# Gathers of 124 rows instead of 128 in a two-layer graph kernel

## The diff under test

A tile holds 124 edges. Gather, add (its destination), ReLU and the matmuls of the segment sum touch partitions 0 to 123 only; the last four partitions of every loaded tile hold copies. The ring has 6 buffers, a group 992 edges, and there are 204 groups in 34 turns; of the last turn group 201 holds 5 tiles and groups 202 and 203 issue one gather each. The one-hot builds, the loads and the matmuls into `z_ps` keep 128 partitions.

```diff
-RING = 7
-TURNS = -(-E // (GROUP * RING))
+ROWS = 124
+GROUP_EDGES = ROWS * TILES
+RING = 6
+TURNS = -(-E // (GROUP_EDGES * RING))
...
-LAST_EDGES = E - (GROUPS - 1) * GROUP
-LAST_TILES = -(-LAST_EDGES // P)
+FULL_GROUPS = E // GROUP_EDGES
+LAST_TILES = -(-(E - FULL_GROUPS * GROUP_EDGES) // ROWS)
...
-STEPS = 5
+STEPS = 6
...
                     pool.indirect_dma_start(
-                        out=gat[:, u, j * D:(j + 1) * D], out_offset=None, in_=table[:, :],
-                        in_offset=bass.IndirectOffsetOnAxis(ap=idx[:, u, j:j + 1], axis=0),
+                        out=gat[0:ROWS, u, j * D:(j + 1) * D], out_offset=None, in_=table[:, :],
+                        in_offset=bass.IndirectOffsetOnAxis(ap=idx[0:ROWS, u, j:j + 1], axis=0),
                     ).then_inc(gathered[u], 16 if j + 1 < tiles else 16 * (TILES + 1 - tiles))
...
-                for u in range(RING - 1):
-                    gather_group(table, m, u, TILES)
-
-                gather_group(table, m, RING - 1, LAST_TILES)
+                for u in range(RING):
+                    group = (TURNS - 1) * RING + u
+                    gather_group(table, m, u, TILES if group < FULL_GROUPS else LAST_TILES if group == FULL_GROUPS else 1)
...
-                act.activation(msg[:, u, :, 0:D], gat[:, u, :].rearrange("p (j d) -> p j d", d=D),
+                act.activation(msg[0:ROWS, u, :, 0:D], gat[0:ROWS, u, :].rearrange("p (j d) -> p j d", d=D),
...
-                    mm = pe.matmul(sum_ps[u % 2][0:rows, 0:WIN], msg[:, u, j, 0:rows], hot[:, u, j, :],
+                    mm = pe.matmul(sum_ps[u % 2][0:rows, 0:WIN], msg[0:ROWS, u, j, 0:rows], hot[0:ROWS, u, j, :],
...
-                    dve.tensor_tensor(gat[:, u, :], z_ps[u % 2][:], gat[:, u, :], ALU.add).then_inc(added[u], 1)
+                    dve.tensor_tensor(gat[0:ROWS, u, :], z_ps[u % 2][0:ROWS], gat[0:ROWS, u, :], ALU.add).then_inc(added[u], 1)
```

More of the change, by code:

```diff
@@ L51 @@
 ZERO_COLS = 790
-STEPS = 5
-assert HALF <= P and N < N_PAD and COLS % ZERO_COLS == 0 and TURNS < 2 ** STEPS and BATCHES <= WIN
+STEPS = 6
+assert GROUPS == 2 * HALF and HALF <= P and FULL_GROUPS >= GROUPS - RING and N < N_PAD and COLS % ZERO_COLS == 0 and TURNS < 2 ** STEPS and BATCHES <= WIN
 def last_user(u, m):
@@ L775, in edges_padded @@
     def edges_padded(a, value=0):
-        a = padded(a, E_PAD, value)
-        last = a[-GROUP:].reshape(TILES, P, *a.shape[1:])
-        a[-GROUP:] = last.swapaxes(0, 1).reshape(GROUP, *a.shape[1:])
-        return a
+        a = padded(a, GROUPS * GROUP_EDGES, value).reshape(GROUPS, ROWS, TILES, *a.shape[1:])
+        a[FULL_GROUPS] = a[FULL_GROUPS].reshape(TILES, ROWS, *a.shape[3:]).swapaxes(0, 1)
+        a = np.concatenate([a] + [a[:, ROWS - 1:]] * (P - ROWS), axis=1)
+        return np.ascontiguousarray(a).reshape(E_PAD, *a.shape[3:])
     def edge_rows(a, value=0):
```

## The computation

```python
# layer 0
msg = relu(x[src] + edge_attr)
agg = segment_sum(msg, dst)
x = layernorm(x + relu(((1 + eps) * x + agg) @ W.T + b))
# layer 1
h = x
m = relu(concat([h[src], h[dst], e], axis=1) @ W1 + b1) @ W2 + b2
x = layernorm(x + segment_sum(m, dst))
```

## Baseline

| | before |
|---|---|
| time of the profiled execution | 3988.05 us |
| its span | 3986.2 us |
| GpSimd (POOL) busy | 2952.1 us, 74% |
| TensorE matmul (PE) busy | 2041.6 us, 51% |
| VectorE (DVE) busy | 887.8 us, 22% |
| ScalarE (ACT) busy | 818.3 us, 21% |
| chain that ended last | POOL 62%, issue 22%, PE 5%, DMA 3% |
| mean granted TensorE clock | 0.617 |
| HBM traffic | 65 GB/s over the span |

### Its profile

One profiled execution on the slowest core, in us unless ns is written; L12 is line 12 of the kernel. 1 busy time (PEld: TensorE's weight loads), 2 busy tenths in 40 slices (PEclk: granted clock), 3 DMA queues, 4 the chain that ended last, 5 costly groups with the idle time before them and its releaser, 6 DMA issues.

```text
span 3986.2 us, 40689 instructions
## 1 busy us (share of the span) xinstructions
PE 2041.6 (51%) x10593; PEld 1713.1 (43%) x10594; DVE 887.8 (22%) x1904; ACT 818.3 (21%) x925; POOL 2952.1 (74%) x3134
## 2 busy tenths in 40 slices
PE   2544444444444444445455555654655555565565
PEld 1323333333333333333355555654545555465454
DVE  2212122122212221222212121222122122212222
ACT  0101011011101110111133232332323333322232
POOL 6777777777777777777577777777777777777775
PEclk9666666666666666566555566565655655655565
DMA  8222222222222222222132222222322322222232
GB/s 139 66 53 62 53 62 62 55 60 62 59 56 62 62 62 53 62 57 67 30 82 69 69 73 69 73 69 69 78 69 69 78 71 72 69 73 73 63 79 55
DMA packets 269079, 265.99 MB, mean 67 GB/s; under 512 B 161939, under 2 KB 172691, under 8 KB 269067
## 3 DMA queue, kind: packets, MB, share of 16 engines
q0 software_dynamic: 100032, 102.63, 13.3%
q1 hardware_dynamic: 128968, 135.74, 12.0%
q10 hardware_dynamic: 40067, 27.49, 2.9%
HBM read 246.21 MB, written 12.87 MB: 65 GB/s over the span
## 4 chain that ended last, share of the span: by engine, by line
POOL 62%; issue 22%; PE 5%; DMA 3%; DVE 2%; ACT 2%; ACTq 2%; DVEq 1%; POOLq 1%; SPq 0%
POOL gat L360 62%; PE z_ps L562 2%; PE sum_ps L501 1%; PE z_ps L508 1%; DMA idx<-in_src 1%; ACTq L397 1%; DMA gat<-A_dram,idx 1%; DMA sum<-zeros 1%; DVE hT L758 1%; ACT L454 1%; ACT attr L454 0%; ACT attr L457 0%; DVE x_b L689 0%; DVE stats L676 0%; POOLq L264 0%
## 5 line engine op out<-in xcount | busy, mean ns | idle before, releaser
L360 POOL DMA_INDIRECT gat<-A_dram,idx x1563 | 1474.8, 944 | 524.0 <-issue 500.9
L360 POOL DMA_INDIRECT gat<-in_x,idx x1563 | 1476.3, 945 | 488.2 <-issue 475.7
L501 PE MATMUL sum_ps<-hot,msg 128*64 128x96 f32 (+1 forms) x6272 | 1009.8, 347 | 1470.0 <-ACT msg L417 1469.9
L501 PEld LDWEIGHTS sum_ps<-hot,msg 128*64 128x64 f32 (+1 forms) x6272 | 908.2, 211 | 1696.3 <-ACT msg L417 1671.4
L417 ACT ACTIVATE msg<-gat 128x512 f32<-128x512 f32 x392 | 244.9, 628 | 2290.4 <-DVE gat L699 1251.3
L562 PE MATMUL z_ps<-B_win,attr 97*128 97x64 f32 x3136 | 581.4, 366 | 197.0 <-ACT attr L457 196.3
L562 PEld LDWEIGHTS z_ps<-B_win,attr 97*128 97x128 f32 x3136 | 568.9, 281 | 211.9 <-issue 187.6
L742 DVE TENSOR_TENSOR gat<-z_ps,gat 128x512 f32<-128x512 f32 x196 | 135.6, 692 | 1246.3 <-DMA gat<-A_dram,idx 1084.8
L647 DVE TENSOR_TENSOR hot<-dst_rel,wide_ps 128x768 f32<-128x768 f32 x392 | 368.8, 947 | 101.8 <-issue 75.8
L699 DVE TENSOR_TENSOR gat<-z_ps,gat 128x512 f32<-128x512 f32 x196 | 135.6, 692 | 1136.9 <-DMA gat<-in_x,idx 1093.6
L517 PE MATMUL z_ps<-attr,ident 128*128 128x512 f32 x392 | 312.0, 904 | 30.4 <-issue 30.3
(11 more groups left out here) (67 smaller groups left out, 424.9 us busy)
## 6 DMA issues: line engine op xcount, KB each, us to landing
attr<-in_dst_row SPq DMA_DIRECT2D x196, 384.0 KB, 3.4
attr<-in_ea SPq DMA_DIRECT2D x196, 256.0 KB, 2.6
gat<-in_x,idx POOLq DMA_INDIRECT x1563
gat<-A_dram,idx POOLq DMA_INDIRECT x1563
idx<-in_src SPq DMA_DIRECT2D x392, 4.0 KB
B_win<-B_dram SPq DMA_DIRECT2D x196, 24.0 KB, 1.7
sum<-zeros ACTq DMA_DIRECT2D x1, 3209.4 KB
sum<-zeros ACTq DMA_DIRECT2D x1, 3160.0 KB
```

Source lines behind the costliest of these rows:

```text
L360: pool.indirect_dma_start(out=gat[:, u, j * D:(j + 1) * D], out_offset=None, in_=table[:, :], in_offset=bass.IndirectOffsetOnAxis(ap=idx[: ...
L501: mm = pe.matmul(sum_ps[u % 2][0:rows, 0:WIN], msg[:, u, j, 0:rows], hot[:, u, j, :], start=(j == 0), stop=(j == TILES - 1))
```

## On the chip

The kernel now needs 31.2% more time.

The kernel became slower: 5234.85 us, the median of two runs (5232.79 and 5236.92), against 3990.46 us, a ratio of 1.312 with a 95% interval of 1.306 to 1.318. The profiled execution took 5236.92 us with a span of 5234.9 us, 1248.7 us longer than before. The lines of the page of the kernel after, in its order: busy time by engine, packets of all queues, the queue of the gathers, the chain, and the two groups of gathers.

What follows compares the result with a forecast made beforehand. GpSimd, issuing gathers back to back, was taken to bound the kernel: 3230 gathers at a cadence of 1.138 us plus 100 us for the rest gave 3776 us, predicted as 3780 us, range 3490 to 4140.

Steps and rivals of the forecast that it cites:

- The count: Gathers GpSimd issues after the change: 1615 in a layer, 3230 in all, 104 more than the 3126 before.
- The rest: Span outside the gather cadence (start, join of the two layers, a few waits, tail): about 85 us before, 100 us forecast.
- The reading of the old queue: Gather queue before the change: 32 packets a gather, 16 of 2 KB with eight rows each and 16 of 4 bytes.
- the even split over four queues: Each gather uses the largest divisor up to 16 of its row count: 4 for 124 rows, 31 rows each.
- 4 packets of 31 rows and 16 small ones remain, 20 instead of 32: Packets of one 124-row gather if even shares are kept: 20, where a 128-row gather had 32.
- The price by packet and by row: GpSimd's time for one gather: a quarter of 944 ns by packet, the rest by row, giving 833 ns for 124 rows.
- The slower side: Outcome of a kernel slower by over 2%, chance 0.28; the range's slow end was 4140 us.
- a fixed price: Rival: a gather still costs 944 ns, or shares stay on 16 queues, giving 4131 us; slower by over 2%, chance 0.28.
- one by row: Rival: a gather's work goes only by its rows, giving 4037 us; within 2%, chance 0.15.

## Afterwards

### Why the prediction was wrong

The change made the kernel slower by 1248.7 us of span, and the main cause is that one gather of 124 rows takes GpSimd 1291 ns where one of 128 rows takes 944. With the 128 rows put back into each gather and all else left as changed, the kernel took 4149.91 us instead of 5234.85. The time of a gather follows the length of the lists that its 16 queues get, one to each DMA engine: 31 entries with 124 rows, 8 with 128.

- That GpSimd bounds the kernel and issues gathers back to back was right, before and after: its gathers and the 0.30 us ahead of each fill 5152 of the 5234.9 us.
- The count was right: 3230 gathers, 104 more. At the old 1.248 us they are worth 130 us. The rest was put at 100 us and measured 83; with 128 rows it was 113, as GpSimd then waits 50 us for indices and buffers.
- The reading of the old queue was right: 32 packets a gather, 16 with eight rows and 16 of 4 bytes, the semaphore writes. So was the even split over four queues: of the 48 packets of a gather of 124 rows, eight carry rows, four of them 16 rows and four 15. The bytes moved by gathers of 120, 62, 124, 102 and 122 rows, each put into the changed kernel, agree with 15, 2, 4, 6 and 2 queues. The Trainium skill (DMA: Bandwidth & Descriptors, "Why a DMA increments its semaphore by 16 and not by 1") has the largest divisor of the row count up to 16. These numbers agree with it.
- The step that failed is "4 packets of 31 rows and 16 small ones remain, 20 instead of 32". It took the twelve queues without rows to carry nothing but their semaphore write, and the gather to get cheaper with fewer packets. A gather had 48 packets and 33297 bytes instead: 24 packets of 64 and 60 bytes fit twelve lists filled up with 31 entries of 4 bytes. So the lists of all 16 queues are as long as those with rows, 496 entries for 124 rows against 128 for 128. The price was put at 833 ns and measured 1291.
- The price by packet and by row, on which that estimate stood, fell too. 102 rows with 48 packets took 1101 ns, 124 rows with 48 took 1291; 62 rows took 1273, 64 rows 906. The price follows the length of a list, some 12.9 ns an entry where rows go to fewer than 16 queues (from 120 rows in lists of 8, 985 ns, to 122 rows in lists of 61, 1667 ns). The 23 entries more, 31 instead of 8, are most of the 347 ns: 297 of them, and 41 are the step from 128 rows to 120, at lists of eight in both.
- The slower side was bounded too low. Both times given against the forecast, 4131 us for a fixed price and 4037 us for one by row, took the 944 ns as the most that a gather of fewer rows can cost, and the range ended at 4140. Every gather before had 128 rows and an even split over 16 queues, so that ceiling had nothing under it.

The Trainium skill (DMA: Bandwidth & Descriptors, "Anatomy of one DMA — SWDGE (gpsimd) path") calls descriptor generation small and says "You can emit a lot of descriptors before the incremental cost shows up". Here a cost that follows the length of the lists shows up at once: from 8 to 17 entries in a list the gather grew from 985 to 1101 ns, and it is GpSimd's own time, which decides.

Two things are inferred, not seen. The trace keeps the sizes of the packets and not the entries in them; that 64 bytes are 16 entries of 4 rests on the packets with rows, which end at the same places (16 and 15 rows of 256 bytes). And that GpSimd spends the time on building the lists rests on the price following their length; a wait for the transfer itself is unlikely, as the 31 rows of one queue took 0.48 us of a cadence of 1.595 us and a gather landed 3.1 us after its issue. No run has lists of unequal length, so whether the filler entries cost time, or only the longest list of rows does, is not shown. What GpSimd does for one entry, and where the 41 ns from 128 rows to 120 and the 9 ns left over come from, stay open.

### What to carry to other kernels

Keep the row count of an indirect gather a multiple of 16; where it can't be, pick one whose largest divisor up to 16 is high, since fewer rows can cost much more: of the seven counts measured here, 122 rows took 1667 ns and 128 rows 944. Before forecasting an odd shape, ask what it does to the work of the engine that builds the transfer, not only to the bytes moved, and leave the slow side of the range open when no row shows the new shape. Packets and bytes divided by the number of transfers tell what a queue really carried.

### What the hardware showed that was not expected

- A gather over fewer than 16 queues moves filler: 24 more small packets and some 1490 bytes on 31808 with 124 rows, with the 16 queues together only 12.8% busy. The price of such a gather was paid in GpSimd's time.
- A packet of these gathers held at most 16 entries: 31 make two packets, 61 make four, and 102 rows in lists of 17 make six more packets under 512 bytes than their ten filled-up queues explain (26 a gather more than with 128 rows, 20 of them filler), one row of 256 bytes on each of six queues. The filler is cut there too, at 64 bytes. Whether the 4096 bytes of 16 rows set the cut is not shown, as all rows here have 256 bytes.
- Halving the rows of an even gather, 128 to 64, saves only 38 of 944 ns: most of the price is fixed.
